# Gated MLP: silu's rounds spread wider, the products' peak joined with down, the front's raw stores begun by ScalarE

## What was changed

The first rounds stand on every 4/3 steps from the fourth step of the up half to its 66th. Of the second rounds only 24 (`N2`) stay in the front, one a step from the 71st on; the other 24 go to the next stage. The gate tiles of the first rounds are loaded in halves, four buffers of 128 x 512 in place of two of 128 x 1024; ScalarE takes the magnitude from the rounded cells. The stores of raw tiles are begun by ScalarE, one step later, and no longer by SyncE.

The two stages behind the front become one, `mlp_back`. Its first pass finds the products' peak, four buffers deep, and does the 24 second rounds that are left, with GpSimd rounding the sigmoid. Of five pairs the last is taken by VectorE alone, with two reductions (the products' maximum and that of their negatives). The weights of down are loaded in six parts, the first two during that pass; the first up tiles of the second pass are loaded ahead too. The product is rounded in one operation, and each quarter of a batch's output is taken out when its own matmuls are done.

```diff
+        N2 = B * IT // 4
...
-            mlp_product(nc, spill, silu_q, *tools)
-            mlp_down(nc, spill, silu_q, up_w, x_in, x_out, gate, scale, inv)
+            mlp_back(nc, spill, silu_q, up_w, x_in, x_out, gate, *tools, N2)
...
-        FIRST, LAST = 2, 54
-        SECOND, END = 56, NI
-        first_at = [NI + FIRST + r * (LAST - FIRST) // NPAIR for r in range(NPAIR)]
-        second_at = [NI + SECOND + r * (END - SECOND) // NPAIR for r in range(NPAIR)]
+        first_at = [NI + 3 + r * 4 // 3 for r in range(NPAIR)]
+        second_at = [NI + 70 + r for r in range(N2)] + [None] * (NPAIR - N2)
...
+        def half(n):
+            return work[:, 1 + n % 4 // 2, n % 2 * S:(n % 2 + 1) * S]
...
-            def load_gate(r):
-                if r == 0:
+            def load_gate(n):
+
+                if n == 0:
                     for u in range(2):
                         sp.wait_ge(s_store[u], NPAIR // 2 * 16)
-                if r >= 2:
-                    sp.wait_ge(s_cell, r - 1)
-                    sp.wait_ge(s_abs, r - 1)
-                sp.dma_start(work[:, 1 + r % 2].rearrange("p (k t) -> p k t", k=2), spilled(0, r)
-                             ).then_inc(s_raw[r % 2], 16)
+                if n >= 4:
+                    sp.wait_ge(s_cell, n - 3)
+                sp.dma_start(half(n), spilled(0, n // 2)[:, n % 2]).then_inc(s_raw[n % 4], 16)
...
-                if i % 2 == 1:
-                    store(i)
...
-                pool.wait_ge(s_raw[r % 2], (r // 2 + 1) * 16)
-                pool.tensor_scalar(cells(r), work[:, 1 + r % 2], inv["gate"][:], None, ALU.mult).then_inc(s_cell, 1)
+                for n in (2 * r, 2 * r + 1):
+                    pool.wait_ge(s_raw[n % 4], (n // 4 + 1) * 16)
+                    pool.tensor_scalar(cells(r)[:, n % 2 * S:(n % 2 + 1) * S], half(n), inv["gate"][:], None,
+                                       ALU.mult).then_inc(s_cell, 1)
...
+            def store(i):
+                m, p = i // NI, i % NI // 2
+                act.wait_ge(s_out, i + 1)
+                act.dma_start(spilled(m, p), out[:, p % 2]).then_inc(s_store[p % 2], 16)
...
-                act.activation(gabs[:, r % 2], work[:, 1 + r % 2], ACT.Abs, scale=inv["gate"][:]).then_inc(s_abs, 1)
+                act.activation(gabs[:, r % 2], cells(r), ACT.Abs).then_inc(s_abs, 1)
...
+                if i and i % 2 == 0:
+                    store(i - 1)
                 copy_out(i)
+            store(2 * NI - 1)
```

More of the change, by code:

```diff
@@ L1119, in front_early, with mlp_front @@
     return gate_w, raw_w, wi, wq, down_w, h_tile, ht_int, ident, amax, step, rstep
-def mlp_front(nc, h_in, hmax_in, weights, ident_in, early, up_w, silu_q, spill, scale, inv, peak, peak_all, mix, find_scale):
+def mlp_front(nc, h_in, hmax_in, weights, ident_in, early, up_w, silu_q, spill, scale, inv, peak, peak_all, mix, find_scale, N2):
     with ExitStack() as ctx:
@@ L1184, in mlp_front @@
         s_gate_scale = sem("s_gate_scale")
-        s_raw = [sem("s_raw0"), sem("s_raw1")]
+        s_raw = [sem(f"s_raw{i}") for i in range(4)]
         s_cell = sem("s_cell")
@@ L1310, in _ @@
                 for r in range(NPAIR):
[L1311 to L1314 removed]
+                    if max(first_at[r] - 3, NI) == i:
+                        load_gate(2 * r)
+                        load_gate(2 * r + 1)
             for u in range(2):
@@ L1614, in _, with mlp_back @@
                         turn_tile((b + 1) * ST + t)
-def mlp_product(nc, spill, silu_q, scale, inv, peak, peak_all, mix, find_scale):
+def mlp_back(nc, spill, silu_q, up_w, x_in, x_out, gate, scale, inv, peak, peak_all, mix, find_scale, N2):
     with ExitStack() as ctx:
         def sb(name, shape, dt=F32):
-            return ctx.enter_context(nc.sbuf_tensor("mp_" + name, shape, dt))
-        sem = stage_semaphores(nc, ctx, "mp_")
+            return ctx.enter_context(nc.sbuf_tensor("b_" + name, shape, dt))
+        sem = stage_semaphores(nc, ctx, "b_")
         W = 2 * S
[L1626 to L1632, removed]
+        NP = IT // 2
+        NPAIR = B * NP
+        NR = 4
+        TAIL = NPAIR - N2
+        wd = [w[:].rearrange("p d i -> p (d i)").rearrange("p (i o) -> p i o", i=IT) for w in up_w]
+        raw = sb("raw", [P, NR, W])
+        up_q = sb("up_q", [P, 2, W], I16)
+        prod_q = sb("prod_q", [P, 2, W], I16)
+        sig_q = sb("sig_q", [P, 2, W], U16)
+        sig = sb("sig", [P, 2, W])
+        p_hi = sb("p_hi", [P, 2, 2, S], F32R)
+        p_lo = sb("p_lo", [P, 2, 2, S], F32R)
+        x_new = sb("x_new", [P, ST, D])
+        pair_peak = sb("pair_peak", [P, 2, NPAIR])
+        gate_col = sb("gate_col", [P, 1])
+        tanh_g = sb("tanh_g", [P, 1])
+        factor = sb("factor", [P, 1])
+        pd = ctx.enter_context(nc.psum_tensor("b_pd", [P, 2, ST, 512], F32))
+        dump = pd[:, 0, 0:2, :].rearrange("p t d -> p (t d)")
+        uabs, sabs = up_q, prod_q
+        s_raw = [sem(f"s_raw{i}") for i in range(NR)]
+        s_wd = [sem(f"s_wd{c}") for c in range(NP)]
+        s_gate = sem("s_gate")
+        s_tanh = sem("s_tanh")
+        s_factor = sem("s_factor")
+        s_sabs = sem("s_sabs")
         s_uabs = sem("s_uabs")
-        s_sabs = sem("s_sabs")
+        s_sig = sem("s_sig")
+        s_sig_q = sem("s_sig_q")
+        s_silu = sem("s_silu")
         s_peak = sem("s_peak")
+        s_clear = sem("s_clear")
         s_top = sem("s_top")
@@ L1638, in mlp_product @@
         s_link = sem("s_link")
-        s_passed = sem("s_passed")
-        s_passed_dve = sem("s_passed_dve")
-        block = ctx.enter_context(nc.Block())
+        s_up = sem("s_up")
+        s_int = sem("s_int")
+        s_hi = sem("s_hi")
+        s_lo = sem("s_lo")
+        s_used = sem("s_used")
+        s_pd = sem("s_pd")
+        s_x = [sem(f"s_x{t}") for t in range(ST)]
+        s_new = sem("s_new")
+        s_store = [sem(f"s_store{t}") for t in range(ST)]
+        block = ctx.enter_context(nc.Block())
@@ new lines, in mlp_back, with cells, up_made, topped @@
+        INT = [t * 11 // 6 for t in range(TAIL)]
+        SIG = [max(0, i - 2) for i in INT]
+        def cells(n):
+            return silu_q[:, n // 2, n % 2 * W:(n % 2 + 1) * W]
+        def signed(n):
+            return n % 5 == 4
+        def up_made(n):
+            return (s_up, n // 5 + 1) if signed(n) else (s_uabs, n - n // 5 + 1)
+        def topped(n):
+            return s_peak, n + 1 + (n + 1) // 5
+        NSIGNED = sum(signed(n) for n in range(NPAIR))
+        def used(n):
+            b, c = n // NP, n % NP
+            return (s_pd, (b + 1) * ST) if c == NP - 1 else (s_used, b * (NP - 1) + c + 1)
@@ L1643, in _, with load @@
         @block.sync
         def _(sp):
[L1645 to L1649, removed]
+            def load(n):
+                m = n - NR
+                if m >= NPAIR:
+                    sp.wait_ge(s_up, NSIGNED + m - NPAIR + 1)
+                elif m >= 0:
+                    sp.wait_ge(*up_made(m))
+                p = n % NPAIR
+                sp.dma_start(raw[:, n % NR].rearrange("p (k t) -> p k t", k=2),
+                             spill["raw"][1][p // 2][:, 2 * (p % 2):2 * (p % 2) + 2, :]).then_inc(s_raw[n % NR], 16)
@@ new lines, in load_down, with load_x, store @@
+            def load_down(c):
+                for part in range(2):
+                    sp.dma_start(f32(wd[part])[:, 2 * c:2 * c + 2, :], spill["down"][part][:, 2 * c:2 * c + 2, :]
+                                 ).then_inc(s_wd[c], 16)
+            def load_x(b, t):
+                if b:
+                    sp.wait_ge(s_store[t], b * 16)
+                sp.dma_start(x_new[:, t, :], x_in[b, t * P:(t + 1) * P, :]).then_inc(s_x[t], 16)
+            def store(b, t):
+                sp.wait_ge(s_new, b * ST + t + 1)
+                sp.dma_start(x_out[b, t * P:(t + 1) * P, :], x_new[:, t, :]).then_inc(s_store[t], 16)
@@ new lines, in _ @@
+            for n in range(NR):
+                load(n)
+            sp.dma_start(gate_col[:], gate).then_inc(s_gate, 16)
+            for n in range(NR, NPAIR + NR):
[3 more added lines that the diff above has]
+            for n in range(NPAIR):
+                b, c = n // NP, n % NP
+                if n + NR < NPAIR:
+                    load(NPAIR + n + NR)
+                if n + 2 < NP:
+                    load_down(n + 2)
+                if b and 1 <= c <= ST:
+                    store(b - 1, c - 1)
+                if 2 <= c <= ST + 1:
+                    load_x(b, c - 2)
@@ L1651, in _, with sigmoid @@
+            for t in range(ST):
+                store(B - 1, t)
+            for t in range(ST):
+                sp.wait_ge(s_store[t], B * 16)
         @block.scalar
         def _(act):
[L1653 to L1660, removed]
+            def sigmoid(t):
+                if t >= 2:
+                    act.wait_ge(s_sig_q, t - 1)
+                act.activation(sig[:, t % 2], cells(N2 + t), ACT.Sigmoid, scale=scale["gate"][:]).then_inc(s_sig, 1)
```

(85 more changed lines are left out.)

139 lines of the change are left out of this document (26 added, 113 removed).

## What the kernel has to compute

```python
def act_qdq(x):                       # one scale for the whole tensor
    scale = jnp.maximum(jnp.max(jnp.abs(x)) / 32767, 1e-12)
    return jnp.clip(jnp.round(x / scale), -32768, 32767) * scale
...
x = act_qdq(x)
up = act_qdq(x @ lpbq_dequant(w_up).T)
gate = act_qdq(x @ lpbq_dequant(w_gate).T)
sig = fixed_qdq_u16(jax.nn.sigmoid(gate))
gate = act_qdq(gate * sig)
o = act_qdq(gate * up)
return o @ lpbq_dequant(w_down).T
...
x = x + jnp.tanh(g_ffn[0]) * _L0_ffn_ref(_layernorm(x), ...)
```

## Baseline

| | before |
|---|---|
| time, median of 3 runs | 4559.38 us (4556.75 to 4560.64) |
| the profiled execution's own time | 4563.54 us |
| its span in the trace | 4561.8 us |
| TensorE busy, share of the span | 81% |
| VectorE busy | 52% |
| ScalarE busy | 35% |
| GpSimd busy | 33% |
| loads of gate tiles in the first rounds | 48, 512 KB each, 4.5 us to landing (median) |

### One profiled run, no edit

One profiled execution on the slowest core, in us unless ns is written; L12 is line 12 of the kernel. 1 busy time (PEld: TensorE's weight loads), 2 busy tenths in 40 slices (PEclk: granted clock), 3 DMA queues, 4 the chain that ended last, 5 costly groups with the idle time before them and its releaser, 6 DMA issues. The chain is left out here.

```text
span 4561.8 us, 54251 instructions
## 1 busy us (share of the span) xinstructions
PE 3710.4 (81%) x18745; PEld 2608.9 (57%) x18745; DVE 2356.8 (52%) x4237; ACT 1605.0 (35%) x2607; POOL 1520.4 (33%) x1328
## 2 busy tenths in 40 slices
PE   6999999967997791299599999997609999999990
PEld 3444444425885570288355555553608888888870
DVE  5676666645555595477466666665102222222224
ACT  3444444422335566311133333343103322333220
POOL 2666666542116600000233333332152122222205
PEclk9999999979998895699699999998559999999995
DMA  3333333323555534454333333333111221122218
GB/s 119 90 101 99 101 100 102 84 82 117 178 175 164 168 113 160 174 161 154 124 80 102 103 103 102 102 82 104 55 52 72 85 85 41 70 85 85 85 30 299
DMA packets 232824, 500.33 MB, mean 110 GB/s; under 512 B 44448, under 2 KB 63088, under 8 KB 227248
## 3 DMA queue, kind: packets, MB, share of 16 engines
q1 hardware_dynamic: 218656, 458.74, 32.0%
q0 software_dynamic: 13968, 39.11, 2.6%
HBM read 264.27 MB, written 132.23 MB: 87 GB/s over the span
## 5 line engine op out<-in xcount | busy, mean ns | idle before, releaser
L417 ACT ACTIVATE a_probs<-a_pst 128x512 f32<-128x512 f32 (+3 forms) x1024 | 462.5, 503 | 988.5 <-PE a_pst L936 518.6
L673 DVE TENSOR_REDUCE a_negmax<-a_pa 128x2 f32<-128x1024 f32 x256 | 313.7, 1226 | 253.9 <-PE a_pa L919 253.4
L936 PE MATMUL a_pst<-a_q_stack,a_k_stack 97*128 97x512 f32 (+3 forms) x1024 | 376.4, 430 | 30.3 <-issue 17.7
L548 POOL TENSOR_TENSOR a_acc<-a_acc,a_probs 128x512 f32<-128x512 f32 x256 | 321.4, 1288 | 147.4 <-ACT a_probs L417 147.4
L670 DVE CUSTOM_DVE_ANT_0 a_pa<-a_pa,a_mask_row 128x384 f32<-128x384 f32 (+2 forms) x512 | 225.3, 482 | 265.8 <-PE a_pa L919 265.3
L936 PEld LDWEIGHTS a_pst<-a_q_stack,a_k_stack 97*128 97x128 f32 x1024 | 184.0, 194 | 261.8 <-ACT a_probs L417 163.2
L2323 PE MATMUL e_ph<-e_xt_hi,e_w_hi 128*128 128x320 f32 x1024 | 317.1, 310 | 14.7 <-POOL e_w_lo L2224 14.7
L2289 DVE TENSOR_TENSOR e_g_lo<-e_g,e_g_hi 128x640 fp32r<-128x640 f32 x128 | 149.1, 1174 | 343.8 <-ACT e_g_hi L2256 343.8
L2323 PE MATMUL e_ph<-e_xt_lo,e_w_hi 128*128 128x320 f32 x1024 | 316.9, 310 | 0.0
L2323 PE MATMUL e_ph<-e_xt_hi,e_w_lo 128*128 128x320 f32 x1024 | 316.9, 309 | 0.0
L1849 PE MATMUL md_pd<-m_up_hi,md_p_hi 128*128 128x512 f32 x384 | 150.5, 392 | 186.6 <-DVE md_p_lo L1799 186.6
(11 more groups left out here) (257 smaller groups left out, 9093.1 us busy)
## 6 DMA issues: line engine op xcount, KB each, us to landing
a_q_stack<-a_qk_hi SPq DMA_DIRECT2D x512, 64.0 KB, 2.0
a_k_stack<-a_qk_hi SPq DMA_DIRECT2D x512, 64.0 KB, 2.0
e_raw<-in_w SPq DMA_DIRECT2D x16, 2048.0 KB, 13.2
gate_raw<-f_out SPq DMA_DIRECT2D x48, 512.0 KB, 2.7
f_work<-gate_raw SPq DMA_DIRECT2D x48, 512.0 KB, 4.5
up_raw<-f_out SPq DMA_DIRECT2D x48, 512.0 KB, 4.1
mp_raw<-up_raw SPq DMA_DIRECT2D x48, 512.0 KB, 4.2
md_raw<-up_raw SPq DMA_DIRECT2D x48, 512.0 KB, 4.0
```

The lines of the kernel that those rows point to most:

```text
L417: act.activation(probs[:, k % 2, j, 0:(q1 - q0) * P], pst[:, n % NS, q0 * P:q1 * P], ACT.Exp, scale=SCALE).then_inc(s_exp, 1)
L548: pool.tensor_tensor(acc[:, j, :], probs[:, 0, j, :] if k == 1 else acc[:, j, :], probs[:, k % 2, j, :], ALU.add).then_inc(s_add_p, 1)
L673: dve.tensor_reduce(negmax[:, j:j + 2, q:q + 1], pa[:], AX.X, ALU.max).then_inc(s_max, 1)
L936: mm = pe.matmul(out[:, q0 * P:q1 * P], k_stack[0:NR, y % 2, j, k * P:(k + 1) * P], q_stack[0:NR, y % 2, j, q0 * P:q1 * P], start=True, st ...
```

## On the chip

The kernel now needs 2.8% less time.

The change made the kernel faster: 4432.64 us median (4422.45 to 4442.86, four runs) against 4559.45 us (four runs by then), a ratio of 0.9723 with a 95% interval of 0.9700 to 0.9746.

What follows compares the result with a forecast made beforehand. In the up half the first round of silu, with GpSimd waiting for raw gate loads, was taken to set the pace, not the products. Savings of 52, 35, 20, 22 and 3 us sum to 132, so 4427 us, range 4388 to 4478.

Steps and rivals of the forecast that it cites:

- The first rounds: Up half of the MLP's front: 3.8 us a round, 48 rounds fall from 234 to 182 us, 52 saved.
- The second rounds: Up half, after the first rounds: some 125 us before; with 24 left, 31 steps need about 90, 35 saved.
- The pass: Pass looking for the products' peak: 144.5 us before, 125 us counted for either engine, 20 saved.
- The start of down: Pass's end to down's first matmul: 30 us, mostly loads of weights; about 8 remain, 22 saved.
- Down's tail: End of down, whose matmuls are kept: shortens by perhaps 3 us.
- The way to a slower kernel: Engines of a round and joined pass in turn: 6.2 us a round, 4.7 us a pair, 4655 us; chance 0.02.

## Review

### Why the prediction was right in sum

**The main cause.** The up half of the front stopped standing still. In the stretch up to silu's peak GpSimd had waited 88.3 us for raw gate tiles and now waits 5.9 us. Before, each of two whole buffers was held 9.8 us a round: 4.5 us for the load, 3.1 us for GpSimd's cells, 2.2 us until ScalarE had taken the magnitude from it. The change halves the buffers and takes the magnitude from the cells. In the two stretches of the up half together the time fell from 373.1 to 271.3 us, 101.8 of the 131.4 us by which the traces differ. Undone alone, the loads in halves cost 21.7 us of the first stretch and the stores in ScalarE's queue 8.7 us; with the first rounds put back on their old steps the kernel took 4468.91 us in place of 4432.64, since the products then stop beside GpSimd's rounds (TensorE at work 165.8 of 192 us, 191.8 of 197 in the changed kernel) and follow behind them. Part of the 101.8 us is work that moved to the pass, as told below.

**The first rounds, 52 us predicted, 53.6 measured.** The step said that without the wait a round takes 3.8 us, a little over ScalarE's work and TensorE's 16 matmuls (3.6 us each), with GpSimd at 3.1 us. A round took 3.8 us, but GpSimd's term was too small: its cells, in two halves, took 1.87 us each, 3.75 us a round, and it hardly idled. TensorE was full beside it; with the rounds on closer steps it was not, and a round still took 3.7 us, so GpSimd alone sets that floor. The size was right and the limiting engine was missed. The step also put the old wait down to the stores in the loads' queue beside the buffers. SyncE had waited 169.3 us of 220 for ScalarE's magnitude and 14.3 us for tiles to store, so it was the buffers; the queue counted for 8.7 us once they were halved. The halves took from 1.56 to 2.61 us, the whole tiles before 2.84 to 3.88 us.

**The second rounds, 35 us predicted, 48.2 measured.** The step took 31 steps of the products behind the last first round, about 90 us. Only some 26 steps were left when silu's peak was known (69.5 us of TensorE's work at 2.7 us a step), as the products had gone on past the step of the last first round. The move of 24 rounds to the next pass is the larger part: with all 48 in the front this stretch took 112.8 us. But that is not a gain of the whole, for the pass gave back 30.2 of those 38.9 us.

**The pass, 20 us predicted, 2.6 us lost.** This is the step that failed: 125 us for either engine, measured 147.5. Two terms were left out of it. The first is the start: VectorE did nothing for 13.2 us until the first silu round had gone through ScalarE and GpSimd. With the tanh moved behind the pass ScalarE started 8.6 us sooner and nothing moved, since GpSimd's first rounding began at the same time all the same. The second is that GpSimd slows VectorE: beside its rounding, VectorE's product of a silu round took 1.70 us on average, and 1.284 us in a kernel in which VectorE did the rounding and GpSimd nothing; the reductions of the tiles taken by VectorE alone took 1.53 and 1.233 us. 24 x 0.42 + 18 x 0.30 is 15.5 us, on the fullest engine. The averages mix operations that began in about the first 1.2 us of a rounding, which took 0.51 to 0.88 us longer, and later ones that kept their time. The sum had no term for either.

The Trainium skill, "SBUF — State Buffer", section "Who interferes with whom", has a VectorE instruction with two SBUF inputs contend with a GpSimd instruction that reads SBUF; the trace agrees in part, 1.70 us against 1.284 us. Operations that began 1.93 us or more into a rounding of 3.6 to 4.5 us had two such inputs too and lost nothing, and no product took over 2.16 us. So the measurement decides: the delay was a part of the other instruction, not the whole.

**The start of down, 22 us predicted, 24.2 measured.** The step said that 30 us between the products' peak and the first matmul were mostly loads of weights, and that about 8 would stay. 6.1 stayed.

**Down's tail, 3 us predicted, 10.5 measured.** The last two outputs had waited 4.5 and 3.0 us for their rows of `x`, each loaded behind the store before it; with four row buffers and a count for each quarter the last one is taken out right behind its matmuls. TensorE's own time in down is nearly the same, 263.7 us before and 262.9 after.

So that the sum of 132 us met 131.4 was in part luck, as errors cancelled: the pass fell 23 us short, and the second rounds and the tail brought 21 us more than was counted. The way to a slower kernel, engines of a round working in turn, did not come about in the front. In the pass it did in part, at the start and between GpSimd and VectorE. The price named for it, 95 us, does not follow from its terms: 6.2 us a round and 4.7 us a pair add 64 and 81 us, which less the other 60 us saved is about 85.

**What stays open.** Some 23 us of the first stretch's gain come from neither of the two parts undone alone; whether the loads and the stores help each other, or the magnitude read from the cells frees the buffers, was not separated by a run; SyncE's 169.3 us of waiting for that magnitude speak for the latter. Nor was the tanh moved and the rounding given to VectorE in one kernel, which would show what the start of the pass is worth. VectorE could also begin with the first reduction: with the tanh moved, both its inputs were ready at 1641.3 us, 8 us before the first product that it waited for.

### What to carry to other kernels

Where one engine waits for loads round after round, count how long a buffer is held, by the load and by every reader, and look at what stands ahead of the load in its queue: 9.8 us for each of two buffers gave 4.9 us a round here. Four half buffers for two whole ones were worth more than a queue without stores, 21.7 against 8.7 us. Fixed places in a stream of steps should match the pace of the slowest engine in the round; closer places make no round quicker and stop the work that they stand in. Work moved to an idle engine is not free if it slows the full one: time the full engine's operations with the neighbour silent before the move is priced.

### What the runs showed of the hardware

GpSimd stands still for some time when it changes between a reduction over the partitions and an elementwise operation. In the front its first rounding began 7.1 us after the reduction ended before the change, 7.7 us after the change and 8.5 us with the tanh moved behind the pass; at the start of the pass it was 11.8 us in that last kernel, some 2 of them the change of stage, with the sigmoid that it needs long done. In the other direction, from the last rounding to silu's peak, it was 5.9 us before the change. The trace shows no releaser, but at the start of each such wait it has two configuration instructions in GpSimd's queue. In the changed kernel:

```profile
L1340 POOLq MODIFY_POOL_CONFIG  x2: 83/83/83, 1362.9 to 1362.9; - x2
...
L1097 POOLq MODIFY_POOL_CONFIG  x2: 11/11/11, 1636.3 to 1636.3; - x2
```

Where VectorE rounded the sigmoid in the pass, and where all second rounds stood in the front, there is no such pair in the pass. The Trainium skill, "GPSIMD Engine Reference", section "2.1 Instruction dispatch", puts about 6 us without a visible instruction on the first call of code that was just loaded. The waits here, 5.7 to 9.6 us from the pair to the next operation, are of that kind and mostly longer; that the longest of them stood beside four 512 KB loads may have to do with it, which no run here tried.

GpSimd's time for the same tile size differs with the operation and its neighbours: 2.84 us at the least for the cells of a whole tile before the change, and 3.63 to 4.49 us for the sigmoid's rounding in the pass.

A VectorE operation with two inputs in SBUF lost 0.51 to 0.88 us when it began in about the first 1.2 us of a rounding by GpSimd, once in a rounding, and nothing when it began 1.93 us in or later; with GpSimd silent none lost anything.

In the stretch up to silu's peak TensorE was at work 187.5 of 251 us before the change, and its granted clock averaged 0.88, between its levels of 1.2 GHz (0.5) and 2.4 GHz (1.0). After the change it was at work 191.8 of 197 us at 1.00, the upper level; with the first rounds on their old steps, at work 165.8 of 192 us, it stayed at 1.00 too. Before the change:

```profile
1362.00:1613.00 251.00, 187.49 (x672) 140.97 (x672) 144.12 (x194) 143.46 (x172) 149.58 (x50) 0.88 0.54 168
```
